# Weighted sum of the expert answers moved to TensorE, and the expert stage written out without register loops

### Which function is being tuned?

```python
# attention layer: x is (16, 256, 256), 16 heads of 16
q, k, v = (x @ w.T + b for each of q, k, v), split into heads; q, k = rope(q), rope(k)
probs = softmax((q @ k.T) * 16 ** -0.5)
x = layernorm(x + (probs @ v) @ out_w.T + out_b)
# expert layer: 16 experts, the best 2 for each of the 4096 rows
p = sigmoid(x @ gate_w.T);  p = p / sum(p);  w, idx = top_k(p, 2);  w = w / sum(w)
y[e] = (silu(x @ gate_e) * (x @ up_e)) @ down_e          # gate_e, up_e 256x128, down_e 128x256
x = layernorm(x + sum over the two chosen e of w[e] * y[e])
```

### Which lines change?

The expert stage is written out: every engine has all 80 blocks as straight code, with constants where it had registers of a loop, and TensorE keeps an expert's offset in a register for the down product two blocks later. ScalarE makes 64 diagonal matrices in this stage, one for each tile and choice, from the identity and the weights. In the tail TensorE adds `x1` (by the identity) and the two answers (by the diagonals) in PSUM, two tiles to a bank and 16 tiles in flight; VectorE takes the statistics from PSUM, GpSimd forms `(var + eps) ** -0.5` and the shift, and ScalarE writes the normalised rows into the place of `x1`, from where they are stored. The first and last group of 4 tiles are loaded and stored as two halves. Cut to its core:

```diff
@@ SP: loads and stores @@
-            for b in range(8):
-                load(b, b, True)
-            with sp.Fori(0, NBLK // 8 - 1) as trip:
-                for u8 in range(8):
-                    load(8 * trip + (8 + u8), u8, False)
+            for b in range(NBLK):
+                load(b)
...
-            for g in range(GROUPS):
-                sp.dma_start(answers[g % 2][:, g // 2], ys_t[:, GT * g:GT * g + GT, :]).then_inc(s_yt[g], 16)
-            for g in range(GROUPS - 1):
-                sp.wait_ge(s_o, GT * g + GT)
-                sp.dma_start(out_t[:, GT * g:GT * g + GT, :], o[:, g % 2]).then_inc(s_out[g % 2], 16)
...
+CHUNKS = ([(0, GT // 2), (GT // 2, GT)] + [(t, t + GT) for t in range(GT, TILES - GT, GT)]
+          + [(TILES - GT, TILES - GT // 2), (TILES - GT // 2, TILES)])
+            for n, (a, b) in enumerate(CHUNKS):
+                g = a // GT
+                sp.dma_start(answers[g % 2][:, g // 2, a - GT * g:b - GT * g], ys_t[:, a:b, :]).then_inc(s_yt[n], 16)
+            for a, b in CHUNKS:
+                sp.wait_ge(s_o, b)
+                sp.dma_start(out_t[:, a:b, :], x1[:, a:b, 0:D]).then_inc(s_out, 16)
@@ GpSimd @@
-                apart(pool)
...
-            with pool.Fori(0, NBLK // 4) as trip:
-                for u4 in range(4):
-                    place_answers(4 * trip + u4, u4)
+            for n, (a, b) in enumerate(CHUNKS):
+                pool.wait_ge(s_zm, b)
+                pool.tensor_scalar(z_var[:, a:b], z_moments[:, a:b, 1], 1.0, EPS, ALU.mult, ALU.add).then_inc(s_zv, 1)
+                pool.tensor_scalar(z_shift[:, a:b], z_moments[:, a:b, 0], -1.0, 0.0, ALU.mult, ALU.add).then_inc(s_zv, 1)
+                pool.wait_ge(s_zv, 2 * n + 2)
+                pool.tensor_tensor(z_rs[:, a:b], z_var[:, a:b], half_neg[:, 0:b - a], ALU.pow).then_inc(s_zr, 1)
+                pool.wait_ge(s_zr, n + 1)
+                pool.tensor_tensor(z_shift[:, a:b], z_shift[:, a:b], z_rs[:, a:b], ALU.mult).then_inc(s_zf, 1)
@@ ScalarE @@
+            def diagonal(n):
+                t, k = n // TOPK, n % TOPK
+                nc.scalar.activation(diags[n], c("ident"), ACT.Identity, scale=w_top[:, k, t:t + 1]).then_inc(s_diag, 1)
+
+            act.wait_ge(s_table, WEIGHT_STEPS)
+            for k in range(NBLK + 1):
+                blk(k)
+                if 2 <= k < 2 + TOPK * TILES:
+                    diagonal(k - 2)
+            for t in range(TILES):
+                act.wait_ge(s_zf, CHUNK_OF[t] + 1)
+                nc.scalar.activation(x1[:, t, 0:D], sums[t % SUMS], ACT.Identity, scale=z_rs[:, t:t + 1],
+                                     bias=z_shift[:, t:t + 1]).then_inc(s_o, 1)
@@ VectorE @@
-            combine(0)
-            for g in range(1, GROUPS):
-                combine(g)
-                final(g - 1)
-            final(GROUPS - 1)
+            for t in range(TILES + 1):
+                if t < TILES:
+                    dve.wait_ge(s_sum, t // 2 * 2 + 2)
+                    V_.bn_stats(z_stats[:, t, :], sums[t % SUMS]).then_inc(s_zs, 1)
+                if t >= 1:
+                    dve.wait_ge(s_zs, t)
+                    V_.bn_aggr(z_moments[:, t - 1, :], z_stats[:, t - 1, :]).then_inc(s_zm, 1)
@@ TensorE @@
-            for k in range(TRIP):
-                blk(k, k)
-            with pe.Fori(0, NBLK // TRIP - 1) as trip:
-                for place in range(TRIP):
-                    blk(TRIP * trip + (TRIP + place), place)
+            for k in range(NBLK + 3):
+                if 0 <= k - 1 < NBLK:
+                    offset[k - 1] = expert(k - 1)
...
+            def x1_into_sum(t):
+                if t >= SUMS:
+                    pe.wait_ge(s_o, (t - SUMS) // 2 * 2 + 2)
+                T.matmul(sums[t % SUMS], ident, x1[:, t, 0:D], start=True, stop=False)
+
+            def answers_into_sum(t):
+                g, m = t // GT, t % GT
+                if t in first_of_chunk:
+                    pe.wait_ge(s_yt[CHUNK_OF[t]], 16)
+                for k in range(TOPK):
+                    mm = T.matmul(sums[t % SUMS], diags[TOPK * t + k], answers[g % 2][:, g // 2, m, (1 - k) * D:(2 - k) * D],
+                                  start=False, stop=(k == TOPK - 1))
+                mm.then_inc(s_sum, 1)
+
+            pe.wait_ge(s_ye, NBLK)
+            early = range(0, SUMS, 2)
+            for t in early:
+                x1_into_sum(t)
+            pe.wait_ge(s_diag, TOPK * TILES)
+            for t in range(TILES):
+                if t not in early:
+                    x1_into_sum(t)
+                answers_into_sum(t)
```

More of the change, by code:

```diff
@@ L67 @@
 ROUTE_STEPS = 6
+TABLE_STEPS, TURN_STEPS, WEIGHT_STEPS = 13, 14, 19
+CHUNKS = ([(0, GT // 2), (GT // 2, GT)] + [(t, t + GT) for t in range(GT, TILES - GT, GT)]
+          + [(TILES - GT, TILES - GT // 2), (TILES - GT // 2, TILES)])
+CHUNK_OF = [n for n, (a, b) in enumerate(CHUNKS) for _ in range(a, b)]
+SUMS = 16
 def runs(i, lag):
@@ L157, in build @@
         probs_f = probs[:].rearrange("p a b s -> p (a b s)")
-        o = probs_f[:, 0:2 * GT * D].rearrange("p (u a h) -> p u a h", u=2, a=GT)
         planes_f = planes[:].rearrange("p u c l t -> p (u c l t)").bitcast(F32)
-        z = planes_f[:, 0:2 * GT * D].rearrange("p (u a h) -> p u a h", u=2, a=GT)
-        yb = planes_f[:, 2 * GT * D:2 * GT * D + 4 * D].rearrange("p (a h) -> p a h", a=4)
+        yb = planes_f[:, 0:4 * D].rearrange("p (a h) -> p a h", a=4)
         V_f = V[:].rearrange("p u t h j -> p (u t h j)")
@@ L166, in build @@
         interT = V_f[:, 2 * D + 4 * I:2 * D + 6 * I].rearrange("p (u t) -> p u t", u=2)
+        diag_homes = (late[:, 2 * E * D:3 * E * D], rope_a[:].rearrange("p c t -> p (c t)"),
+                      rope_b[:].rearrange("p c t -> p (c t)"), outT[:].rearrange("p u g t -> p (u g t)"))
+        diags = [home[:, n * P:(n + 1) * P] for home in diag_homes for n in range(home.shape[1] // P)]
         xg = probs_f[:, 0:8 * ROW].rearrange("p (a h) -> p a h", a=8)
@@ L178, in build @@
         y_f = y[:].rearrange("p t d -> p (t d)")
-        z_stats = y_f[:, 0:2 * GT * 6].rearrange("p (u a n) -> p u a n", u=2, a=GT)
-        z_moments = y_f[:, 2 * GT * 6:2 * GT * 8].rearrange("p (u a n) -> p u a n", u=2, a=GT)
-        z_var, z_inv, z_rs = (y_f[:, 2 * GT * n:2 * GT * (n + 1)].rearrange("p (u a) -> p u a", u=2) for n in (8, 9, 10))
+        z_stats = y_f[:, 0:6 * TILES].rearrange("p (t n) -> p t n", n=6)
+        z_moments = y_f[:, 6 * TILES:8 * TILES].rearrange("p (t n) -> p t n", n=2)
+        z_var, z_shift, z_rs = (y_f[:, n * TILES:(n + 1) * TILES] for n in (8, 9, 10))
         ps_score = ctx.enter_context(nc.psum_tensor("ps_score", [P, 2, 4, S], F32))
@@ L185, in build @@
         ps_unit = ctx.enter_context(nc.psum_tensor("ps_unit", [P, 2, 512], F32))
+        banks = ([ps_score[:, a, n:n + 2, :].rearrange("p t d -> p (t d)") for a in range(2) for n in (0, 2)]
+                 + [ps_max[:, a].rearrange("p t d -> p (t d)") for a in range(2)] + [ps_unit[:, a] for a in range(2)])
+        sums = [banks[n // 2][:, n % 2 * D:(n % 2 + 1) * D] for n in range(SUMS)]
         s_const, s_wqk, s_w, s_experts = (sem("const_loaded"), sem("qk_weights_loaded"), sem("weights_loaded"),
@@ L224, in build @@
         s_ys = [sem(f"block_y_written{u}") for u in range(4)]
-        s_yt = [sem(f"answers_loaded{g}") for g in range(GROUPS)]
+        s_yt = [sem(f"answers_loaded{n}") for n in range(len(CHUNKS))]
         s_warm = sem("silu_table_loaded")
[L227 to L230, removed]
+        s_diag, s_sum = sem("weight_diagonals"), sem("answers_summed")
+        s_zs, s_zm, s_zv, s_zr, s_zf, s_o = (sem("z_stats"), sem("z_moments"), sem("z_var_eps"), sem("z_rstd"),
+                                             sem("z_shift"), sem("out_done"))
+        s_out = sem("out_written")
         def unit(name, dt=F32):
@@ L256, in was_emptied @@
             engine.wait_ge(emptied[name], b + 1)
-        def apart(engine):
-            engine.nop(nofuse=True)
         N_W_DMA = 5
@@ L336, in _, with load @@
                 sp.dma_start(xs_dram[bass.ds(at, P), :], pads[e * P:(e + 1) * P, :]).then_inc(s_padded, 16)
-            def load(b, u8, first):
-                at = sp.value_load(tab_i[0:1, 1, bass.ds(b, 1)], min_val=0, max_val=SLOTS - P)
-                if not first:
+            def load(b):
+                u8 = b % 8
+                at = sp.value_load(tab_i[0:1, 1, b:b + 1], min_val=0, max_val=SLOTS - P)
+                if b >= 8:
                     sp.wait_ge(s_xt, b - 7)
@@ L356, in _ @@
                 sp.wait_ge(s_ys[u], 16 * NBLK // 4)
-            for g in range(GROUPS):
-                sp.dma_start(answers[g % 2][:, g // 2], ys_t[:, GT * g:GT * g + GT, :]).then_inc(s_yt[g], 16)
-            for g in range(GROUPS - 1):
-                sp.wait_ge(s_o, GT * g + GT)
-                sp.dma_start(out_t[:, GT * g:GT * g + GT, :], o[:, g % 2]).then_inc(s_out[g % 2], 16)
[L362 to L367, removed]
```

(124 more changed lines are left out.)

### What did one profiled run look like?

The page is one execution under the profiler, slowest core; times in us unless marked ns, Lnnn a source line. Parts: engine busy times, 40 slices in busy tenths (PEclk is TensorE's granted clock), DMA queues, the critical chain, the costliest instruction groups (busy, mean ns, idle before and its releaser), DMA issues.

```text
span 670.8 us, 14021 instructions
## 1 busy us (share of the span) xinstructions
PE 523.4 (78%) x3784; PEld 386.2 (58%) x3785; DVE 424.6 (63%) x1218; ACT 307.8 (46%) x636; POOL 363.9 (54%) x425
## 2 busy tenths in 40 slices
PE   4376899999999999999998998239999999970000
PEld 3243667777677776777776665128786867750000
DVE  4163667777787777777877652324554545546997
ACT  1213666775677576667767664203333333330000
POOL 3844556777877787787777325412554545550000
PEclk9676999999999999999999998578999999995555
DMA  8364545344444443444344501164554545439622
GB/s 287 108 223 131 157 126 170 111 126 140 130 108 141 136 133 107 138 137 125 100 131 136 176 32 48 40 174 128 150 151 132 157 126 164 134 103 328 235 94 94
DMA packets 101399, 93.37 MB, mean 139 GB/s; under 512 B 8624, under 2 KB 91952, under 8 KB 101040
## 3 DMA queue, kind: packets, MB, share of 16 engines
q1 hardware_dynamic: 93600, 72.41, 36.5%
q0 software_dynamic: 6912, 18.95, 8.7%
q10 hardware_dynamic: 832, 1.32, 0.7%
HBM read 44.08 MB, written 27.36 MB: 107 GB/s over the span
## 4 chain that ended last, share of the span: by engine, by line
PE 58%; DVE 16%; ACT 9%; issue 7%; SPq 5%; DMA 3%; POOL 2%; POOLq 0%; DVEq 0%; ACTq 0%
PE ps_score L1077 11%; PE ps_unit L960 8%; PE ps_score L934 7%; PE ps_unit L1095 6%; PE ps_max L946 5%; PE ps_unit L981 5%; PE ps_unit L1003 5%; PE ps_unit L966 4%; DVE planes L883 4%; PE ps_score L1069 3%; DVE negmax L656 3%; SPq L294 3%; ACT x L532 2%; DVE attn L683 2%; DVE y L889 2%
## 5 line engine op out<-in xcount | busy, mean ns | idle before, releaser
L656 DVE TENSOR_REDUCE negmax<-ps_max 128x2 f32<-128x512 f32 x256 | 169.8, 684 | 61.6 <-PE ps_max L946 61.2
L484 ACT ACTIVATE probs<-ps_score 128x1024 f32<-128x1024 f32 x128 | 130.5, 1023 | 56.7 <-PE ps_score L934 52.5
L463 POOL DMA_INDIRECT ys_dram<-planes,answer_i x80 | 76.7, 959 | 86.3 <-DVE planes L850 72.2
L946 PE MATMUL ps_max<-stacks 96*128 96x256 bf16 x512 | 100.7, 281 | 17.1 <-DMA stacks<-planes 14.2
L1077 PE MATMUL ps_score<-wgu,V 128*128 x320 | 88.2, 399 | 0.0
L393 POOL DMA_INDIRECT xs_dram<-x,slot_i x64 | 63.3, 990 | 39.0 <-DVE slot_i L707 22.4
L934 PE MATMUL ps_score<-stacks 98*128 98x256 bf16 x512 | 78.3, 276 | 0.7 <-ACT probs L484 0.7
L960 PE MATMUL ps_unit<-xT_qk,wqk 128*128 128x256 f32 x256 | 67.3, 410 | 13.3 <-ACT rope_b L493 8.1
L401 POOL TENSOR_TENSOR rope_b<-rope_b,cst 128x512 f32<-128x512 f32 x32 | 40.7, 1271 | 67.1 <-ACT rope_b L493 67.1
L946 PEld LDWEIGHTS ps_max<-stacks 96*128 96x128 bf16 x512 | 47.1, 100 | 46.7 <-DVE negmax L656 15.0
L981 PE MATMUL ps_unit<-probs,V 128*32 128x256 f32 x1024 | 69.4, 389 | 2.0 <-ACT rope_b L493 1.7
(11 more groups left out here) (121 smaller groups left out, 865.7 us busy)
## 6 DMA issues: line engine op xcount, KB each, us to landing
stacks<-planes SPq DMA_DIRECT2D x384, 64.0 KB
probs<-xs_dram SPq DMA_DIRECT2D x80, 129.0 KB, 2.1
xT_qk<-in_xT SPq DMA_DIRECT2D x16, 256.0 KB, 2.8
wgu<-in_gup SPq DMA_DIRECT2D x4, 1024.0 KB, 7.3
xT_v<-in_xT SPq DMA_DIRECT2D x16, 256.0 KB, 2.8
xn<-in_x SPq DMA_DIRECT2D x16, 256.0 KB
wgu<-ys_dram SPq DMA_DIRECT2D x4, 1024.0 KB, 12.1
stacks<-ys_dram SPq DMA_DIRECT2D x4, 1024.0 KB, 13.3
```

What stands on the lines that cost most here:

```text
L463: pool.indirect_dma_start(out=ys_dram, out_offset=bass.IndirectOffsetOnAxis(ap=answer_i[:, u4:u4 + 1], axis=0), in_=yb[:, u4, :], in_offse ...
L484: nc.scalar.activation(probs[:, slot], ps_score[:, pair % 2], ACT.Exp, scale=SCALE).then_inc(s_exp, 1)
L656: V_.tensor_reduce(negmax[:, :, h // 8, h % 8], ps_max[:, h % 2], X, ALU.max, negate=True).then_inc(s_red, 1)
L946: mm = T.matmul(ps_max[:, head % 2, qt, :], stacks[0:QROWS, b % 3, 0, head, qt * P:(qt + 1) * P], stacks[0:QROWS, b % 3, 1, head, :], star ...
```

### How fast was the old version?

| | before |
|---|---|
| median of 3 runs | 671.69 us (669.81 to 673.06) |
| the profiled execution: its own time, its span | 672.68 us, 670.8 us |
| busy over the span: TensorE (PE), VectorE (DVE), ScalarE (ACT), GpSimd (POOL) | 78%, 63%, 46%, 54% |
| mean granted TensorE clock, as a share of full speed | 0.898 |

### Did it help?

Change in run time: -3.7%.

The changed kernel takes 646.12 us (median of 4 runs, 644.86 to 647.68) against 671.92 us before (median of 4, 669.81 to 673.06). The ratio is 0.9626, with a 95% interval of 0.9597 to 0.9655.

What follows compares the result with a forecast made beforehand. The prediction took TensorE to bound the expert stage and the new tail, VectorE the old tail. About 10 us from the stage and 15 from the tail, 25 off 671.7, gave 646 us, range 639 to 657 in 8 cases of 10.

Steps and rivals of the forecast that it cites:

- 15 from the tail: Tail, sums moved from VectorE to TensorE: end at 656 us on the old scale, 15 less than the span of 670.8.
- TensorE sets the pace of the expert stage, and its loop costs pauses: Expert stage: TensorE's parts follow without a gap, 1.67 us a block; pauses of 2.6 us at three jumps, 2.0 at entry.
- About 10 us: Expert stage: straight code takes away the loop's jump and entry pauses, a gain of about 10 us.
- The diagonals fall into ScalarE's idle time: Expert stage: making the diagonals on ScalarE costs nothing.
- 88 products at 0.43 us, 38 us, and 3 us for the slow clock and for load traffic: Tail on TensorE: 88 of 96 products after the first half group lands at about 608 us; sums end at about 649.
- The 2 us for the clock: Start of the tail's sums: 2 us added for first products at half clock after TensorE idled.
- The 1 us for slower matmuls: Tail's sums: 1 us added for matmuls slowed under the load traffic.
- VectorE and the loads aren't the limit: Tail: VectorE, with 0.59 us a tile left, and the loads, all landed by 630 us, do not set the pace.
- 0.8 us of statistics, 1.8 on GpSimd, 0.9 on ScalarE and 3.5 for the store: End of the tail: what the last half group needs after sums end at about 649, reaching 656 us on the old scale.
- The way to the other side: Tail: TensorE's clock stays at 0.50, 88 products take 76 us, kernel about 682 us; slower given 0.04.

### Why was the prediction right in the total, and which steps missed?

The time was forecast at 646 us, by 10 us from the expert stage and 15 from the tail (which is 646.7 from 671.7), and it came out at 646.12. That closeness is luck: the expert stage gave 14.3 us, the tail 12.1, and 0.7 went back between them, so that misses of 4.3 us one way and 3.6 the other cancelled.

**The main cause.** Two gains of about the same size add up: the pauses and slower blocks of TensorE's register loop are gone from the expert stage, and in the tail a tile costs three products of TensorE, 1.3 us, where it cost 1.8 us of VectorE. With the expert stage alone written out, the kernel took 658.49 us, 0.9808 of before; with the new tail alone and the loops put back, 659.41 us, 0.9827. The product of the two ratios is 0.9638, and both together measured 0.9626. Each half shows in its own stretch: the stage fell from 148.7 to 133.7 us with straight code alone, the tail from 66.4 to between 54.3 and 55.8 us with the sums on TensorE.

**"TensorE sets the pace of the expert stage, and its loop costs pauses": right, and shown.** With TensorE's loop alone put back, and every other engine in straight code, the stage took 148.4 us, as with all loops (148.7 us in the kernel before). The pauses were put at 2.0 us for the entry and 2.6 for each of three jumps, 10 us, and that is what they measured. What the loops of the other engines would cost beside straight code on TensorE is not shown.

**"About 10 us" for the expert stage: mis-sized, 14.3 measured.** The forecast took the pauses and stopped there. It left out what the same traces had: a block between the pauses took 1.667 us in the loop (521.01 to 534.35 us is eight blocks) and takes 1.628 in straight code, 0.04 us on 64 blocks or 2.5 us; and the last blocks behind the loop took 5.4 us where they now take 4.4. With 10 us of pauses that is 13.5; the rest, under 1 us, is not attributed. A part of each pause is two further loads of a register: with these eight loads alone added to the straight code, the stage took 138.2 us instead of 134.4, 0.8 to 1.2 us a pair. If they cost the same in the loop, 1.6 to 1.8 us of a jump's 2.6 and 0.8 of the entry's 2.0 come with the loop itself.

What in the loop takes it was not isolated, but the trace of the kernel before has some of it. At the three jumps TensorE's sequencer took 0.21 to 0.24 us for the branch, where straight code has none, and the loads of an expert's offset right behind a jump took longer than the usual 0.30 us. First the branch of the kernel before and its two loads behind the second jump, then the loads of the changed kernel (ns, least, median, most):

```profile
L1101 PEldq COMPARE_BRANCH  x4: 83/218/238, 507.0 to 595.3; - x4
L1056 PEldq TENSOR_LOAD <-tab_i x2: 532/557/582, 536.8 to 538.5; - x2
L1013 PEldq TENSOR_LOAD <-tab_i x62: 295/300/423, 480.4 to 579.7; - x62
```

At the entry no branch is taken and the loads took 0.30 to 0.31 us, and still 2.0 us were lost. The Trainium skill, "Runtime: NRT & Kernel Launch", section "Instruction fetch mechanics", says that a taken branch whose target isn't in the current window of code forces a fetch before execution goes on. In the kernel before, the queues that load code carried no packet from 506 to 590 us, a stretch with all three later jumps, and the pauses were there; the straight code had such packets in every stretch and no pause. A fetch by these queues is therefore not the cause at those three jumps. All queue rows of the kernel before for 506 to 516 us, and the instruction queues of the changed kernel for the same stretch (packets, MB, share of 16 engines):

```profile
q1 hardware_dynamic: 720, 0.66, 23.9%
q0 software_dynamic: 227, 0.60, 19.0%
```

```profile
q8 instruction: 1, 0.02, 0.9%
q14 instruction: 2, 0.02, 0.7%
```

**"The diagonals fall into ScalarE's idle time": right.** The stage took 134.4 us with them and 133.7 without; the 0.7 us lies in the first 16 blocks, and the other 64 took 103.9 us in both.

**"88 products at 0.43 us, 38 us, and 3 us for the slow clock and for load traffic": right.** The sums took 39.8 us. The first ones ran at half clock for 3.2 us, which cost 1.8 us: seven products took 4.9 us where 3.0 is due. The 2 us for the clock rested on the start of the expert stage, said to recover within 5 us; counted from the first transpose at 451.61 us, the clock stood at half there until about 458.4, 6.8 us. The 1 us for slower matmuls was not needed; at the full clock every product took 0.43 us with the DMA engines full. That TensorE and not the loads sets this pace was shown by taking out the products of `x1`: the sums then took 30.6 us, 9.2 less, which is 10.4 us for 24 products less 1.1 for a longer stretch at half clock. The Trainium skill, "FP8 and Floating Point Precision", section "TensorE Precision Notes", says that true float32 takes four passes through the array; 4 times 256 columns at 2.4 GHz is 0.427 us as an estimate, and the trace agrees with 0.43.

**"VectorE and the loads aren't the limit": right.** Neither stands in the chain between the first answers' arrival and the last sum.

**"0.8 us of statistics, 1.8 on GpSimd, 0.9 on ScalarE and 3.5 for the store": the step that missed.** It sums to 7.0 us and measured 10.6 (632.43 to 643.0 us). GpSimd took 3.1 us instead of 1.8, since the last half group found the one before it still in GpSimd's four operations. That is a matter of order on VectorE: it aggregates the statistics of tile 29 only behind the statistics of tile 30, which wait for the sums of tiles 30 and 31. The sum of tile 29 was done by 629.9 us, but its aggregation started at 632.80, and so GpSimd began both half groups after the last sum.

The other part is the end. It came 5.8 us after the last row was written, where it had been 3.45 with the old tail. What it waited for was not the store, which had landed 3.6 us before, but GpSimd. The `DRAIN` with which GpSimd closes the program started at 635.95 us, beside its last operation, and took 6.87 us; the span ended 0.2 us after it. In the kernel before, GpSimd's `DRAIN` also ended 6.6 us after GpSimd's last operation, but at 609.5 us, where it cost nothing. With the last four tiles written by VectorE instead, ScalarE was done 3 us earlier, GpSimd as late as before, and the span ended at 643.0 us as before. Had GpSimd been done early, the store would have ended the program about 3.2 us sooner, by an estimate from SyncE's own closing `DRAIN` at 639.6 us. The forecast had no term for this.

**One term was not in the forecast:** the first load came 4.75 us behind the last down product instead of 4.05. The last blocks are now faster than GpSimd's 1.27 us for each indirect store, so when the last product ends at 583.99 us, one store has just begun and two are still to come. It gives back 0.7 us.

**The way to the other side did not come about.** It was that the clock stays at half through the tail, 682 us. In five of the six traces with the new tail it was at half for the first 3 to 6 us of the sums and then came back; in the sixth it did not fall.

### What carries over to other kernels?

A register loop on the engine that sets the pace costs more than its jump: here 2.0 us at the entry, 2.6 at each of three jumps and 2.4% on every block between, most of the 14 us of 149 that straight code gained. Read the pitch inside the loop against that of the straight blocks ahead of it, which the same trace shows, and write out that engine first. When an elementwise tail on one busy engine can be written as products by diagonals, cost it by the product's measured time, add the slow clock after the wait for its data, and cost the last group as the last of a queue, not alone. Read also how long each engine's closing `DRAIN` takes, and keep an engine with a long one, here GpSimd with 6.6 us behind its last operation, out of the last steps.

### What did the runs show of the hardware?

- The half clock after a wait lasts a varying time. The same sums, after the same kind of wait, ran 3.2 us at half clock (1.2 of 2.4 GHz) in the changed kernel, 5.8 us with four engines' loops put back, which made that tail 1.3 us longer, and not at all with the last group on VectorE. The Trainium skill, "TensorE: Matmul & The Clock Gate", section "What's actually happening", has the ramp as varying from run to run; the traces agree.
- A second load of a register on TensorE costs about 0.47 us where two blocks in a row each have one more (3.8 us for eight).
- TensorE's products take longer behind a gap in their issue, at the full granted clock: 0.61 us for a group of two instead of 0.43. The profile, which models the ends of matmuls, gives the first half of a product there 0.45 to 0.48 us instead of 0.38. It was so for about three blocks behind a loop's jump, and in straight code at doubled register loads.
- GpSimd's closing `DRAIN` ended 6.6 us after its last operation in all eight traces, and the program ended 0.2 us after the last engine's `DRAIN`. In the six traces with GpSimd at work in the tail that was GpSimd's, and the program ended 5.8 us after the last row was written; in the two with the old tail it was SyncE's, and it ended 3.1 to 3.5 us after it.
